# Attention values made from the keys by a transposing DMA instead of TensorE transposes and a ScalarE copy

### What is the reference?

```python
Wdkv = x @ latent_w + latent_b                  # 64 x 36 x 72: keys and values
q = jnp.einsum('btc,hcl->bhtl', x, Wd_w) + Wd_b[None, :, None, :]   # 16 heads
scores = jnp.einsum('bhtl,bsl->bhts', q, Wdkv) / sqrt(d_head)
scores = jnp.where(causal, scores, -jnp.inf)
attn = softmax(scores)
y = jnp.einsum('bhts,bsl->bhtl', attn, Wdkv)
z = jnp.transpose(y, (0, 2, 1, 3)).reshape(b, t, h * 72)
return z @ out_w + out_b
```

### Which lines change?

`v` gets two buffers and 128 rows, `kst` gets 80 rows and 128 columns for each image (the added ones set to zero once by GpSimd), and a DMA issued by SyncE turns the whole of `kst` into `v`, behind the moves of q of the same group and ahead of the moves of z and the turning of the shares in the same step. The eight transposes of a step on TensorE, the ScalarE copy and their semaphores are gone. TensorE now waits for the DMA ahead of the first values product, and ScalarE waits for it before it overwrites `kst`.

```diff
--- before.py
+++ after.py
@@ -469,8 +469,11 @@
             qt_memory = sb("qt_memory", [P, 2 * NJ * G * H * T8], F16, two)
             qt = qt_memory[0:L, :].rearrange("l (s j i r) -> l s j i r", s=2, j=NJ, i=G)
             qt_rest = sb("qt_rest", [L, 2, PAIRS, 2 * H * REST], F16, two)
-            kst = sb("kst", [L, G, 3, TOK], F16, two)
-            v = sb("v", [3 * TOK, G, L], F16, two)
+
+            VL = 80
+            kst_rows = sb("kst", [VL, G, P], F16, two)
+            kst = kst_rows[0:L, :, 0:3 * TOK].rearrange("l i (s k) -> l i s k", s=3)
+            v = sb("v", [P, 2, G, VL], F16, two)
             s = sb("s", [P, SW], F32, two)
             e = sb("e", [P, SW], F32, two)
             a = sb("a", [P, SW], F32, two)
@@ -556,8 +559,8 @@
             y_rest_lo = sem("y_rest_lo")
             z_moved = sem("z_moved")
             z_last_moved = sem("z_last_moved")
-            v_turned = sem("v_turned")
-            v_kept = sem("v_kept")
+            kst_zero = sem("kst_zero")
+            v_moved = [sem(f"v_moved{n}") for n in range(2)]
             out_psum = sem("out_psum")
             out_kept = sem("out_kept")
             o_turned = sem("o_turned")
@@ -657,6 +660,9 @@
                     return aT_moved[n - 3], 16 * (g + 1)
                 return (aT_act, 2 * g + n // 2 + 1) if n in (0, 2) else (aT_dve, g + 1)
 
+            def v_there(g):
+                return v_moved[g % 2], 16 * (g // 2 + 1)
+
             def by_row(q):
 
                 return q.rearrange("p (w r) -> p r w", w=GRID)
@@ -719,14 +725,25 @@
                         sp.dma_start_transpose(aT_memory[:, 3 + n, :].rearrange("k (q r) -> k q r", r=P),
                                                ap_rows[:, 4 + 2 * n:6 + 2 * n, :, :].rearrange("p i j k -> p (i j k)")).then_inc(aT_moved[n], 16)
 
+                def turn_values(g):
+                    sp.wait_ge(q_lo, QN * (g + 1))
+                    if not early(g, 2):
+                        sp.wait_ge(pv, G * (g - 1))
+                    sp.dma_start_transpose(v[:, g % 2, :, :], kst_rows[:, :, :].rearrange("l i k -> l (i k)")).then_inc(v_moved[g % 2], 16)
+
                 def step(g, has_values, has_out, has_q):
                     if has_q:
                         move_q(g + 1)
+                        turn_values(g + 1)
                     if has_values:
                         move_z(g - 1)
                     turn_shares(g)
 
-                pipeline(step, lambda: move_q(0))
+                def first():
+                    move_q(0)
+                    turn_values(0)
+
+                pipeline(step, first)
                 move_z(GROUPS - 1)
                 for t in range(TILES):
                     k, w = divmod(t, GRID)
@@ -789,8 +806,6 @@
                     if n == 0:
                         pe.wait_ge(share_hi, g + 1)
                         pe.wait_ge(share_lo, g + 1)
-                    if n == 1:
-                        pe.wait_ge(v_kept, g + 1)
                     if n >= 2:
                         pe.wait_ge(*aT_kept(g, n - 2))
                     elif n == 0 and not early(g, 1):
@@ -806,7 +821,7 @@
 
                     n = 1 + i // 2
                     if i == 0:
-                        pe.wait_ge(v_kept, g + 1)
+                        pe.wait_ge(*v_there(g))
                         pe.wait_ge(*aT_kept(g, 0))
                         if not early(g, 1):
                             pe.wait_ge(y_rest_lo, g)
@@ -817,19 +832,11 @@
                     if i > 1 or not early(g, 1):
                         pe.wait_ge(y_lo, G * g + i - 1)
                     b = i % 2
-                    pe.matmul(ps[0:L, Y_BANKS[b], :].rearrange("p (h j t) -> p j h t", j=NJ, t=T8), v[:, i, :],
+                    pe.matmul(ps[0:L, Y_BANKS[b], :].rearrange("p (h j t) -> p j h t", j=NJ, t=T8), v[0:3 * TOK, g % 2, i, 0:L],
                               aT[:, n, b * NJ * P:(b + 1) * NJ * P], start=True, stop=True)
-                    pe.matmul(ps[0:L, 7, :].rearrange("p (h i t) -> p h i t", i=G, t=REST)[:, :, i, :], v[:, i, :],
+                    pe.matmul(ps[0:L, 7, :].rearrange("p (h i t) -> p h i t", i=G, t=REST)[:, :, i, :], v[0:3 * TOK, g % 2, i, 0:L],
                               aT[:, 0, (i // 2) * P + b * (P // 2):(i // 2) * P + (b + 1) * (P // 2)],
                               start=True, stop=True).then_inc(pv, 1)
-
-                def v_turn(g):
-                    if not early(g, 1):
-                        pe.wait_ge(*aT_kept(g - 1, 1))
-                    bank = ps[0:3 * TOK, 5, :].bitcast(F16)
-                    for i in range(G):
-                        mm = pe.transpose(bank[:, i * L:(i + 1) * L], kst[:, i, :, :].rearrange("p s k -> p (s k)"), ident16[0:L, 0:L])
-                    mm.then_inc(v_turned, 1)
 
                 def out_product(g, m, n):
                     c, (w, part) = n // 3, ((ow_hi, 0), (ow_hi, 1), (ow_lo, 0))[n % 3]
@@ -973,8 +980,6 @@
                     for i in range(G):
                         if has_values:
                             values(g - 1, i, False)
-                        if i == G - 1:
-                            v_turn(g)
                         q(i + 2)
                         if early(g, 1) and i < 3:
                             turn_ternary(i)
@@ -1013,8 +1018,10 @@
                             act.wait_ge(q_moved, 16 * LC * g)
                         nc.scalar.activation(qp[:, c, 0, :].rearrange("p (r w) -> p r w", w=GRID), by_row(ps[:, Q_BANKS[c % 2], 0:GT]), ACT.Identity, bias=qbias[:, c:c + 1]).then_inc(q_hi, 1)
                     else:
-                        if not early(g, 1):
-                            act.wait_ge(v_turned, g)
+                        if early(g, 1):
+                            act.wait_ge(kst_zero, 1)
+                        else:
+                            act.wait_ge(*v_there(g - 1))
                         for copy in range(2):
                             ins = nc.scalar.activation(kst[:, :, copy, :].rearrange("p i (r w) -> p i r w", w=GRID), k_psum(c), ACT.Identity, bias=kbias[:, 0:1])
                         ins.then_inc(q_hi, 1)
@@ -1132,11 +1139,6 @@
                             slot(STEP7_SLOTS[i])
                     if has_values:
                         y_high_rest(g - 1)
-                    act.wait_ge(v_turned, g + 1)
-                    if not early(g, 1):
-                        act.wait_ge(pv, G * g)
-                    nc.scalar.copy(v[:, :, :].rearrange("p i l -> p (i l)"),
-                                   ps[0:3 * TOK, 5, :].bitcast(F16)[:, 0:G * L]).then_inc(v_kept, 1)
                     if has_out:
                         for m in (1, 0):
                             out_keep(g - 2, m)
@@ -1430,6 +1432,7 @@
                         ins = pool.tensor_tensor(seg(a, n), seg(e, n), per_tile(rtotal, n), ALU.mult)
                     ins.then_inc(shares, 1)
 
+                pool.memset(kst_rows[:, :, :], 0.0).then_inc(kst_zero, 1)
                 pool.memset(ap_rest[:, :, :, :], 0.0).then_inc(ap_zero, 1)
                 pool.memset(ap_rows[:, :, :, :], 0.0).then_inc(ap_zero, 1)
                 pool.wait_ge(memsets, 4)
```

### Where does the old version spend its time?

The page is one execution under the profiler, slowest core; times in us unless marked ns, Lnnn a source line. Parts: engine busy times, 40 slices in busy tenths (PEclk is TensorE's granted clock), DMA queues, the critical chain, the costliest instruction groups (busy, mean ns, idle before and its releaser), DMA issues.

```text
span 416.5 us, 8577 instructions
## 1 busy us (share of the span) xinstructions
PE 322.6 (77%) x3153; PEld 244.1 (59%) x3153; DVE 308.0 (74%) x755; ACT 255.3 (61%) x441; POOL 168.4 (40%) x214
## 2 busy tenths in 40 slices
PE   0799979385939678897998989775949986776974
PEld 0699979254628465775767577653626554443542
DVE  2278977665988888777787978868544999998782
ACT  2165557637473837576384758637645578788785
POOL 1776876330311203011120301115406468888572
PEclk9999989777786959999999999996779999999899
DMA  8958600022223347372834636260254000000001
GB/s 298 349 127 303 229 2 0 2 66 65 61 68 66 104 135 142 106 175 82 169 110 139 148 108 176 84 163 0 63 117 129 2 15 25 27 25 28 25 28 63
DMA packets 50313, 41.89 MB, mean 101 GB/s; under 512 B 24672, under 2 KB 49504, under 8 KB 49760
## 3 DMA queue, kind: packets, MB, share of 16 engines
q1 hardware_dynamic: 49984, 41.25, 35.0%
q10 hardware_dynamic: 288, 0.10, 0.2%
HBM read 13.55 MB, written 2.36 MB: 38 GB/s over the span
## 4 chain that ended last, share of the span: by engine, by line
PE 25%; DVE 19%; ACT 13%; DMA 7%; issue 6%; SPq 6%; POOL 3%; ACTq 0%; DVEq 0%; POOLq 0%
PE ps L758 8%; SPq L709 6%; DMA z_memory<-y 5%; PE ps L836 4%; DVE qt_memory L1264 3%; PE ps L886 3%; PE ps L783 3%; ACT ap_rows L1107 2%; DVE total L1215 2%; PE ps L916 2%; ACT qt_memory L1071 2%; DVE hmax L1267 2%; PE ps L820 2%; DVE y L1248 2%; DVE qp L1165 2%
## 5 line engine op out<-in xcount | busy, mean ns | idle before, releaser
L836 PE MATMUL ps<-z_memory,ow_hi 128*128 128x288 f16 x288 | 65.9, 293 | 3.3 <-DMA z_memory<-y 3.2
L1421 POOL TENSOR_TENSOR e<-s,top 128x64 f32<-128x64 f32 (+4 forms) x40 | 18.5, 496 | 120.4 <-DVE top L1208 120.4
L1014 ACT ACTIVATE qp<-ps,qbias 128x288 f16<-128x288 f32 x72 | 36.1, 501 | 28.0 <-PE ps L758 27.6
L1394 POOL TENSOR_TENSOR xnT_lo<-xnT_hi 128x1024 f32<-128x1024 f32 x18 | 34.1, 1893 | 41.3 <-ACT xnT_hi L1050 36.9
L1248 DVE TENSOR_TENSOR y<-ps,y 72x512 f16<-72x512 f32 x56 | 37.7, 674 | 14.3 <-ACT y L1033 14.2
L758 PE MATMUL ps<-xnT_hi,wq_hi 128*128 128x288 f16 x144 | 44.4, 308 | 4.6 <-DVE qp L1165 2.3
L783 PE MATMUL ps<-kst,qt_memory 72*128 72x8 f16 (+3 forms) x768 | 30.4, 174 | 20.7 <-DVE qt_memory L1179 20.7
L758 PE MATMUL ps<-xnT_lo,wq_hi 128*128 128x288 f16 x144 | 43.8, 304 | 0.0
L758 PE MATMUL ps<-xnT_hi,wq_lo 128*128 128x288 f16 x144 | 43.7, 304 | 0.0
L1165 DVE SCALAR_TENSOR_TENSOR qp<-ps,qbias,qp 128x288 f16<-128x288 f32 x72 | 36.6, 509 | 8.7 <-ACT qp L1014 8.2
L783 PEld LDWEIGHTS ps<-kst,qt_memory 72*128 72x128 f16 x768 | 27.9, 99 | 24.9 <-issue 22.9
(11 more groups left out here) (167 smaller groups left out, 895.9 us busy)
## 6 DMA issues: line engine op xcount, KB each, us to landing
qT_memory<-qp SPq DMA_DIRECT2D x72, 144.0 KB
z_memory<-y SPq DMA_DIRECT2D x63, 144.0 KB
xr<-in_x_dram SPq DMA_DIRECT2D x2, 2304.0 KB, 11.7
xr<-in_x_dram SPq DMA_DIRECT2D x2, 1152.0 KB, 8.7
out_dram<-h SPq DMA_DIRECT2D x18, 128.0 KB, 1.7
z_memory<-qT_memory SPq DMA_DIRECT2D x9, 144.0 KB
wd<-in_L_attn_Wd_w_dram SPq DMA_DIRECT2D x2, 576.0 KB
z_memory<-in_L_attn_out_w_dram SPq DMA_DIRECT2D x9, 128.0 KB
```

Source lines behind the costliest of these rows:

```text
L836: mm = pe.matmul(ps[:, out_bank(g, m), 0:GT], w[:, c, m * P:(m + 1) * P], z[:, g % 2, c, part, :], start=(n == 0), stop=(n == 3 * LC - 1))
L1014: nc.scalar.activation(qp[:, c, 0, :].rearrange("p (r w) -> p r w", w=GRID), by_row(ps[:, Q_BANKS[c % 2], 0:GT]), ACT.Identity, bias=qbias ...
L1394: pool.tensor_tensor(square[:, s % 2, :], relu[:, s % 2, :], relu[:, s % 2, :], ALU.mult).then_inc(square_done, 1)
```

### What were the times without the change?

| what | before |
|---|---|
| median of 3 runs | 417.99 us |
| profiled execution, its own time | 418.33 us |
| span of the profiled execution | 416.5 us |
| PE busy | 322.6 us (77%) |
| DVE busy | 308.0 us (74%) |
| ACT busy | 255.3 us (61%) |
| POOL busy | 168.4 us (40%) |
| chain that ended last | PE 25%, DVE 19%, ACT 13%, DMA 7%, issue 6%, SPq 6% |

### Did it help?

Run time went up by 1.6%.

The changed kernel took 425.28 us (median of 4 runs, 423.68 to 426.12) against 418.40 us for the kernel before beside it (4 runs, 417.69 to 419.65): a ratio of 1.0157, with a 95% interval of 1.0114 to 1.0199. The profiled execution took 426.12 us, its span was 424.1 us, and TensorE's mean granted clock was 0.907 of full speed (0.917 before).

What follows compares the result with a forecast made beforehand. It took a loop through four queues, with z last, to bound the kernel. Six steps with z 0.9 us late cost 5.4 us, and added traffic about cancelled the small gains: 423.4 us, range 417.0 to 429.5 us.

Steps and rivals of the forecast that it cites:

- six steps with z late by 0.9 us each: On SyncE, z starts behind the new DMA in six steps, 0.9 us later each: 5.4 us lost.
- 1.58 us for the DMA's issue: On SyncE, median issue time of a step's two existing transposing DMAs; the new one would hold SyncE until 245.7 us.
- a gain of 0 to 0.2 us a step: Removing 0.56 us of TensorE transposes and 0.65 us of ScalarE copying, both off the path, gains 0 to 0.2 us a step.
- the DMA's traffic beside z's: The new DMA's transfer beside z's moves may add a little, about what the gains return.
- The strongest way to a faster kernel: ScalarE's later waits absorb z's lateness and its freed 0.65 us shortens most of eight steps: about 414 us; faster: chance 0.14.
- has room on SyncE's queue: On SyncE, the two other transposing DMAs of a step have room, while z has none.

### Why was the forecast right, and where its sum was not?

**Main cause.** The change made the kernel slower, 425.28 us against 418.40 us (ratio 1.0157), chiefly because SyncE issues the new transposing DMA ahead of z (the nine DMAs that move y to z_memory), and the next step cannot begin its copies of y and its output product until z has landed. With that one DMA moved behind z, and all else as changed, the kernel took 421.94 us (ratio 1.0050): 3.6 us less by the medians over the kernel before beside each (6.9 and 3.3 us), about 4.5 us by the ratios (1.07% of 418.6 us). With TensorE's old transposes kept as well, the same move took 424.32 us to 418.86 us (ratios 1.0121 and 0.9991), about 5.4 us. The forecast said 5.4 us, from six steps with z late by 0.9 us each. That step held in its mechanism. The second cause, which the forecast did not have, is a lower clock of TensorE, worth some 2 us.

**How late z is.** The forecast took 1.58 us for the DMA's issue, the median of the two larger ones (128 partitions) already in the kernel. The new one, with 80 partitions, took 1.21 us. z then started 0.69 us behind the last copy of y instead of 0.07 us, so it was late by 0.62 us and not by 0.9 us, and two steps at full clock grew by 0.54 and 0.71 us. Six times 0.62 us is 3.7 us. That is near the some 4 us by which the two kernels with z late stay above the kernel before once their lower clock is allowed for (an estimate: over 25 runs of the kernel before, 0.01 less of mean clock goes with 1.6 us more; the changed kernel's mean clock was 0.908 against 0.921, about 2 of its 6.1 us in the mean). So the term of the sum was too large, 5.4 us for some 3.7 to 4 us. That the forecast of 423.4 us still came within 2 us of the measured time is in part luck: the term's excess stood in for the loss by the clock.

**What the removed work was worth.** This step failed. The forecast counted a gain of 0 to 0.2 us a step for taking eight transposes from TensorE and a copy from ScalarE, and took both to be simply off the path. Leaving them out, with no DMA in their place, made the kernel slower by a little: 421.33 us against 418.63 us (ratio 1.0041, 1.0002 to 1.0080). It is the transposes and not the copy: with the DMA behind z and no copy in either kernel, the transposes kept but unread gave 418.86 us, and without them it was 421.94 us (ratios 0.9991 and 1.0050; 2.5 us by the ratios). The transposes had done something by being there: without them TensorE's gap ahead of the scores, where it waits for the tiled q, is 1.64 us in most steps instead of 1.24 us, and the granted clock, averaged over a run, is lower (medians of 0.911 and 0.913 against 0.921 and 0.922). In the changed kernel's trace the clock was 0.50 of full, the lower of the two levels, 1.2 GHz, from 226 to 232 us, in the products behind a gap of 1.65 us (the scores began at 224.60 us); a group of products that had a period of 0.28 us had one of 0.40 us there, and that step was 25.79 us long against 23.70 us (some 0.6 us of it by z's lateness). Putting eight transposes that nobody reads into the gap, with the DMA behind z, gave 419.35 us, a ratio of 1.0004, where the same kernel without them had 1.0050: about 1.9 us, with intervals that overlap, but nine of the ten runs without them longer than the longest with them.

The Trainium skill, on its page "TensorE: Matmul & The Clock Gate", section "What's actually happening", says that TensorE's clock is throttled by default and that its recent activity releases it. The runs agree: with z on time, work that nobody reads moved the median granted clock from 0.911 to 0.9185 or 0.921, and the time back to that of the kernel before.

The clock does not follow the gap alone. Of the five steps 2 to 6 of the attention (it has eight) in each profiled execution, a stretch behind the scores ran at 0.50 in none before the change, in three after it, in three with the old transposes kept and z late (two behind 1.24 us, one behind 2.42 us), in two with the transposes kept and z on time (both behind 1.24 us), and in two with the filled gap (behind 2.08 and 1.19 us). So a single trace does not show the effect of the gap; only the mean clocks and times over the runs do, and what decides a single low stretch stays open. With z late, keeping the transposes gave 424.32 us against 425.28 us, and their intervals overlap.

**The transfer and the copy.** The forecast left a little for the DMA's traffic beside z's. The trace shows none: in the four steps whose chain of waits shows z landing, it took 10.33, 9.76, 11.15 and 9.97 us from the first issue of z to its landing in the changed kernel, and 10.50, 9.83, 11.09 and 10.14 us in the same steps before. With the DMA behind z and the transposes kept, the kernel took 418.86 us, ratio 0.9991 (0.9957 to 1.0024), so the transfer there and the loss of ScalarE's 0.65 us copy in each step come to nothing together. With the transposes and the copy left out, the kernel took 421.33 us without the DMA and 421.94 us with it behind z, which the noise does not tell apart. So each seems to be worth little, as forecast for the copy, though no run has the copy alone taken out. The strongest way to a faster kernel, in which the freed time of ScalarE shortens most steps (414 us), did not come about. The forecast also held that the turning of the shares (the two other transposing DMAs of a step) has room on SyncE's queue, and it has: with the DMA between z and it, it started 7.7 to 8.2 us behind the first move of z instead of 6.1 to 6.6 us, in that kernel of 418.86 us.

**The total.** The forecast was 423.4 us in a range of 417.0 to 429.5 us. The measured time, 425.28 us, lies in it, with two terms off in opposite directions: the queue's lateness per step was smaller than forecast, and a loss of some 2 us by the clock was taken for a small gain.

### What carries over to other kernels?

Before a transfer is added to an engine's queue, ask what stands behind it there and whether that is what the next step waits for: here moving the same DMA from ahead of z to behind it returned 3.6 to 5.5 us, and behind z no cost of it showed. Work of TensorE that is off the path may still hold up its clock, so taking it away can cost time; compare the mean granted clock over several runs, as one trace can mislead. And take the issue time of a DMA from one of its own size if the trace has one.

### What was not expected of the hardware?

- Eight transposes of 0.56 us a step, off the path, were worth about 2 to 3 us of a 418 us kernel. Removing them and the copy that went with them gave a ratio of 1.0041; with the copy gone in both kernels, keeping them gave 0.9991 instead of 1.0050, and a filler of 0.61 us in five steps 1.0004.
- Stretches at half the clock came behind gaps of 1.19 to 2.42 us between dense products, most often of 1.24 or 1.64 us, in some steps and not in others of the same kernel. Over 25 runs of the kernel before, 0.01 less of mean clock went with 1.6 us more. In the kernel with only the transposes and copies left out, a step with a mean clock of 0.93 was 25.02 us long and those of 0.87 were 25.86 and 26.31 us, against 23.82 us at full clock.
- A transposing DMA of 80 by 1024 elements of 2 bytes held SyncE for 1.20 to 1.31 us ahead of z, and up to 2.23 us behind the nine moves of z, where nothing waited for it.
